# One more iteration between the self-attention projections and their attention, two sets of stacks, and a bias row moved to TensorE

**Profiler page.** One profiled execution on the slowest core, in us unless ns is written; L12 is line 12 of the kernel. 1 busy time (PEld: TensorE's weight loads), 2 busy tenths in 40 slices (PEclk: granted clock), 3 DMA queues, 4 the chain that ended last, 5 costly groups with the idle time before them and its releaser, 6 DMA issues.

```text
span 1003.0 us, 17049 instructions
## 1 busy us (share of the span) xinstructions
PE 748.8 (75%) x5784; PEld 535.8 (53%) x5784; DVE 558.5 (56%) x1198; ACT 449.8 (45%) x844; POOL 505.5 (50%) x588
## 2 busy tenths in 40 slices
PE   5848877979768668575689898998987866677770
PEld 3714454546445425344375767575756755566660
DVE  7456578687796776878455656564853423101101
ACT  1324645537345254252447565655564432233330
POOL 1111565856758677566264545554448684215104
PEclk8958888979899788796799999998998887788985
DMA  3635555555455252343756464655266374356532
GB/s 132 168 95 176 159 149 159 153 178 171 123 168 150 90 166 77 102 135 96 235 151 202 149 193 151 183 163 182 71 225 202 117 217 139 107 166 196 167 99 58
DMA packets 141109, 150.87 MB, mean 150 GB/s; under 512 B 17230, under 2 KB 114526, under 8 KB 141022
## 3 DMA queue, kind: packets, MB, share of 16 engines
q1 hardware_dynamic: 121646, 134.04, 44.5%
q0 software_dynamic: 4096, 8.40, 2.9%
q10 hardware_dynamic: 15280, 7.34, 2.6%
HBM read 98.93 MB, written 50.40 MB: 149 GB/s over the span
## 4 chain that ended last, share of the span: by engine, by line
PE 43%; DVE 21%; issue 12%; DMA 7%; ACT 6%; POOL 5%; SPq 4%; ACTq 2%; POOLq 0%; DVEq 0%
PE small L608 9%; DVE max_a L1091 6%; PE sums L464 5%; PE small L542 5%; PE big L312 4%; PE big L313 3%; PE big L451 3%; PE big L314 3%; POOL fold_gh L1535 2%; DMA fold_gh<-y_dram,y_slots 2%; DVE one_hot L1226 2%; PE small L528 2%; DVE top_if L1224 1%; DMA k_stack<-parts_dram 1%; DVE fold_gh L1321 1%
## 5 line engine op out<-in xcount | busy, mean ns | idle before, releaser
L807 ACT ACTIVATE probs<-big 128x1024 f32<-128x1024 f32 x112 | 109.1, 1030 | 35.5 <-PE big L451 35.5
L608 PE MATMUL small<-setup_or_hidden 128*128 128x128 f32 x848 | 124.6, 290 | 0.0
L1535 POOL DMA_INDIRECT fold_gh<-y_dram,y_slots x64 | 65.4, 1023 | 115.4 <-DMA y_dram<-key_or_y 80.0
L608 PEld LDWEIGHTS small<-setup_or_hidden 128*128 128x128 f32 x848 | 104.4, 194 | 7.6
L1500 POOL TENSOR_TENSOR buffer<-buffer,rec_b 128x1024 f32<-128x1024 f32 x32 | 60.9, 1903 | 92.9 <-DVE rec_b L1185 92.9
L1091 DVE TENSOR_REDUCE max_a<-big 128x4 f32<-128x1024 f32 x83 | 99.5, 1215 | 9.4 <-PE big L427 9.3
L1525 POOL DMA_INDIRECT xs_dram<-xn,slots x64 | 64.8, 1012 | 58.8 <-DVE slots L1255 43.6
L1492 POOL TENSOR_TENSOR buffer<-buffer,max_b 128x1024 f32<-128x1024 f32 x32 | 60.8, 1901 | 57.0 <-DVE max_b L1169 57.0
L464 PE MATMUL sums<-probs,v_cols 128*32 128x256 f32 x1024 | 81.2, 401 | 5.9 <-ACT probs L807 5.9
L1321 DVE TENSOR_TENSOR fold_gh<-small,fold_gh 128x256 fp32r<-128x256 f32 x53 | 22.1, 419 | 110.5 <-ACT fold_gh L859 110.4
L1468 POOL TENSOR_TENSOR shift<-r_b,mask_neg 128x1024 f32<-128x1024 f32 x32 | 74.9, 2365 | 16.3 <-DVE mask_neg L1115 16.1
(11 more groups left out here) (264 smaller groups left out, 1856.8 us busy)
## 6 DMA issues: line engine op xcount, KB each, us to landing
fold_gh<-w_dram SPq DMA_DIRECT2D x53, 512.0 KB
setup_or_hidden<-w SPq DMA_DIRECT2D x53, 258.0 KB
u_all<-buffer SPq DMA_DIRECT2D x32, 256.0 KB, 3.4
buffer<-a_all SPq DMA_DIRECT2D x16, 512.0 KB, 4.1
r_b<-r_all SPq DMA_DIRECT2D x16, 512.0 KB, 5.4
buffer<-u_all SPq DMA_DIRECT2D x16, 512.0 KB, 6.2
fold_gh<-xs_dram SPq DMA_DIRECT2D x53, 128.0 KB
y_dram<-key_or_y ACTq DMA_DIRECT2D x53, 128.0 KB, 1.9
```

The costliest lines, as they stand in the source:

```text
L608: last = eng.matmul(ps[:, m * D:(m + 1) * D], hidden[t % 2][:, f, m * P:(m + 1) * P], w2_t[t % NW][:, f * D:(f + 1) * D], start=False, sto ...
L807: eng.activation(probs[u % NPROB][:, :, :].rearrange("p h s -> p (h s)"), big.at("key", b, u)[:, :], ACT.Exp, scale=SCALE_A).then_inc(sem[ ...
L1535: eng.indirect_dma_start(yb[b % 2][:, at, :], None, y_dram[GROUP_OF[b]], bass.IndirectOffsetOnAxis(ap=y_slots[:, b, at:at + 1], axis=0), b ...
```

**Timings so far.**

| | before |
|---|---|
| median of 3 runs | 1005.47 us (1002.29 to 1005.77) |
| the profiled execution | 1004.69 us, span 1003.0 us |
| PE busy | 748.8 us (75%) |
| PEld busy | 535.8 us (53%) |
| DVE busy | 558.5 us (56%) |
| ACT busy | 449.8 us (45%) |
| POOL busy | 505.5 us (50%) |
| mean granted TensorE clock | 0.874 |
| DMA traffic | 150.87 MB, mean 150 GB/s |

**Computes.**

```python
# x: (16, 256, 128); ctx: (16, 64, 128); mask: (16, 256, 64)
q, k, v = heads(ln(x) @ Wq.T), heads(ln(x) @ Wk.T), heads(ln(x) @ Wv.T)      # 16 heads of 8
x = x + merge(softmax(q @ k.T / sqrt(8)) @ v) @ W_out.T
q, k, v = heads(ln(x) @ Xq.T + bq), heads(ctx @ Xk.T + bk), heads(ctx @ Xv.T + bv)   # 16 heads of 64
p = where(mask == 0, 0, softmax(where(mask == 0, -1e20, q @ k.T / sqrt(64))))
x = x + merge(p @ v) @ Wo.T + bo
h = ln(x)                                                                    # top 2 of 8 experts
w, e = top_k(h @ w_router.T, 2); w = softmax(w)
x = x + sum over the 2 chosen e of w_e * (gelu(h @ w1[e].T + b1[e]) @ w2[e].T + b2[e])
```

**Patch.** It has six parts.

1. Norm, q and k of a batch run at j+4 in place of j+3, so that one whole iteration lies between them and the attention of the batch. The stacks, their place in DRAM and the transposed input have two copies each; all stacks of a batch are loaded at once, in the iteration before their first use.
2. The row `r` is split into three bf16 rows at the start. TensorE adds it to the cross scores with one matmul of three rows per 512 columns. The broadcast load of `r` and GpSimd's `add_mask` are gone; VectorE adds the mask alone.
3. The router's choice has two operations less on VectorE: the index is compared without a copy to float, and the sum of the two one-hot rows is left to TensorE's `rank`, which has ten matmuls in place of five.
4. The first four units of the value side (the cross-attention values of the first batches) have a buffer each in place of one for all.
5. In the loop over the last tiles, tile t+1 is transposed, copied and split before `up` and `gelu` of tile t. Its `w1` is loaded unsplit (half the bytes) and split by VectorE.
6. The order of the calls in all five streams is changed, and the streams begin at j = -5.

Two sets of stacks, loaded ahead:

```diff
-    xt, xt_hi, xt_lo = sb("xt", [P, S]), sb("xt_hi", [P, S], F32R), sb("xt_lo", [P, S], F32R)
+    xt = [sb(f"xt_{n}", [P, S]) for n in range(2)]
+    xt_hi, xt_lo = sb("xt_hi", [P, S], F32R), sb("xt_lo", [P, S], F32R)
     parts, rest = sb("parts", [P, NPIECE, 2, S], BF16), sb("rest", [P, 2 * S])
     v_cols = sb("v_cols", [P, ST, NH, 32])
-    q_stack, k_stack = sb("q_stack", [P, NH // 2, S], BF16), sb("k_stack", [P, NH // 2, S], BF16)
+    q_stack, k_stack = ([sb(f"{c}_stack_{n}", [P, NH // 2, S], BF16) for n in range(2)] for c in "qk")
...
                 return
             m, h0 = u // 4, 4 * (u % 4)
-            pe.wait_ge(f"stacks_{u % 4 // 2}", 64 * (b + 1))
+            pe.wait_ge(f"stacks_{b % 2}", 64 * (b // 2 + 1))
             ps = big.take(pe, "max", b, u)
             for k in range(4):
                 at, rows = PLACE[k], slice(k % 2 * HALF, k % 2 * HALF + ROWS)
-                last = eng.matmul(ps[:, at * S:(at + 1) * S], q_stack[rows, (h0 + k) // 2, m * P:(m + 1) * P],
-                                  k_stack[rows, (h0 + k) // 2, :], start=True, stop=True)
+                last = eng.matmul(ps[:, at * S:(at + 1) * S], q_stack[b % 2][rows, (h0 + k) // 2, m * P:(m + 1) * P],
+                                  k_stack[b % 2][rows, (h0 + k) // 2, :], start=True, stop=True)
             last.then_inc(sem["max_ps"], 1)
...
-        for j in range(-4, NB + 3):
-            l, a, bb, d, c = j + 3, j + 2, j + 1, j, j - 1
+        for j in range(-5, NB + 3):
+            l, a, bb, d, c = j + 4, j + 2, j + 1, j, j - 1
...
         def keep_xt(b):
             if not inside(b):
                 return
-            ac.wait_ge("v_ps", b)
+            ac.wait_ge("v_ps", b - 1)
             ac.wait_ge("turn_x", b + 1)
-            eng.activation(xt[:, :], small.at("turn_x", b)[:, 0:S], ACT.Copy).then_inc(sem["xt"], 1)
+            eng.activation(xt[b % 2][:, :], small.at("turn_x", b)[:, 0:S], ACT.Copy).then_inc(sem["xt"], 1)
...
         def store_parts(b):
             if not inside(b):
                 return
-            for g in range(2):
-                sp.wait_ge(f"stacks_{g}", 64 * b)
+            sp.wait_ge(f"stacks_{b % 2}", 64 * (b // 2))
+            sp.wait_ge("parts_out", 96 * b)
             sp.wait_ge("part2", b + 1)
             to = 0
             for n in range(NPIECE, 0, -1):
-                eng.dma_start(parts_dram[0, to:to + n].rearrange("k p s -> p k s"), parts[:, 0:n, 0, :]).then_inc(
+                eng.dma_start(parts_dram[b % 2][0, to:to + n].rearrange("k p s -> p k s"), parts[:, 0:n, 0, :]).then_inc(
...
-        def load_stacks(b, g):
-            if not inside(b):
-                return
-            pairs = slice(4 * g, 4 * g + 4)
+        def load_stacks(b):
+            if not inside(b):
+                return
             sp.wait_ge("const_k_ones", 2)
-            sp.wait_ge("key_sc", 8 * (b - 1) + 4 * (g + 1))
+            sp.wait_ge("key_sc", 8 * (b - 1))
             sp.wait_ge("parts_out", 96 * (b + 1))
             for half in range(2):
                 for c, stack_ in ((0, q_stack), (1, k_stack)):
                     eng.dma_start(
-                        stack_[half * HALF:half * HALF + ROWS, pairs, :],
-                        parts_dram[c].rearrange("k (d a half) s -> half (k d) a s", d=DK, half=2)[half][:, pairs]).then_inc(
-                        sem[f"stacks_{g}"], 16)
+                        stack_[b % 2][half * HALF:half * HALF + ROWS, :, :],
+                        parts_dram[b % 2][c].rearrange("k (d a half) s -> half (k d) a s", d=DK, half=2)[half]).then_inc(
```

The row on TensorE, and no `add_mask`:

```diff
-            ve.wait_ge("shift", 2 * (b + 1))
+            ve.wait_ge("mask", b + 1)
+            for k in range(2):
+                ve.wait_ge(f"u_out_{k}", 64)
             ve.wait_ge("xs_ps", 2 * b + m + 1)
             eng.tensor_tensor(s_b[:, m, :, :], big.at("xs", b, m)[:, :].rearrange("p (h t) -> p h t", h=NX),
-                              shift[:, m, :, :], ALU.add).then_inc(sem["masked"], 1)
+                              mask_neg[:, m, :].unsqueeze(1).to_broadcast([P, NX, T2]), ALU.add).then_inc(
+                sem["masked"], 1)
             ve.wait_ge("masked", 2 * b + m + 1)
             eng.tensor_reduce(max_b[:, m, :], s_b[:, m, :, :], AX.X, ALU.max).then_inc(sem["max_b"], 1)
...
+            pe.wait_ge("r_in", 16 * (b + 1))
             ps = big.take(pe, "xs", b, m)
+            r_rows = slice(b % 2 * HALF, b % 2 * HALF + NPIECE)
             for k in range(2):
                 cols = slice(k * 512, (k + 1) * 512)
+                eng.matmul(ps[:, cols], ones_b[r_rows, :], r_t[r_rows, cols], start=True, stop=False)
                 last = three_passes(ps[:, cols], x2t_hi[:, m * P:(m + 1) * P], x2t_lo[:, m * P:(m + 1) * P],
-                                    a_hi[:, cols], a_lo[:, cols])
+                                    a_hi[:, cols], a_lo[:, cols], start=False)
             last.then_inc(sem["xs_ps"], 1)
...
-        def add_mask(b):
-            if not inside(b):
-                return
-            po.wait_ge("masked", 2 * b)
-            po.wait_ge("r_in", 16 * (b + 1))
-            po.wait_ge("mask", b + 1)
-            for m in range(ST):
-                eng.tensor_tensor(shift[:, m, :, :], r_b[:, :, :],
-                                  mask_neg[:, m, :].unsqueeze(1).to_broadcast([P, NX, T2]), ALU.add).then_inc(
-                    sem["shift"], 1)
-
...
             sp.wait_ge("a_lo", b)
             eng.dma_start(a_b, a_all[b]).then_inc(sem["a_in"], 16)
-            sp.wait_ge("r_out", 16)
-            sp.wait_ge("shift", 2 * b)
-            eng.dma_start(r_b[:, :, :].rearrange("p h t -> p (h t)"), r_all[b].partition_broadcast(P)).then_inc(
-                sem["r_in"], 16)
+            sp.wait_ge("r_out", 16 * NPIECE)
+            sp.wait_ge("xs_ps", 2 * (b - 1))
+            sp.wait_ge("r_in", 16 * b)
+            eng.dma_start(r_t[b % 2 * HALF:b % 2 * HALF + NPIECE, :], r_all[:, b, :]).then_inc(sem["r_in"], 16)
```

The router's choice and rank:

```diff
-            ve.wait_ge("choose_step", 4 * b + 1)
+            ve.wait_ge("choose_step", 2 * b + 1)
             for m in range(ST):
                 last = eng.max_index(top_i[:, m, :], top_v[:, m, :], logits[:, m, :])
             last.then_inc(sem["choose_step"], 1)
-            ve.wait_ge("choose_step", 4 * b + 2)
-            eng.tensor_copy(top_if[:, :, :], top_i[:, :, 0:2]).then_inc(sem["choose_step"], 1)
-            ve.wait_ge("choose_step", 4 * b + 3)
-            eng.tensor_tensor(one_hot[:, b, :, :, :].rearrange("p m k e -> p (m k) e"),
-                              iota8[:, :].unsqueeze(1).to_broadcast([P, 2 * ST, NE]),
-                              top_if[:, :, :].rearrange("p m k -> p (m k)").unsqueeze(2).to_broadcast([P, 2 * ST, NE]),
-                              ALU.is_equal).then_inc(sem["choose_step"], 1)
-            ve.wait_ge("choose_step", 4 * b + 4)
-            ve.wait_ge("rank", b)
-            eng.tensor_tensor(chosen[:, :, :], one_hot[:, b, :, 0, :], one_hot[:, b, :, 1, :], ALU.add).then_inc(
+            ve.wait_ge("choose_step", 2 * b + 2)
+            eng.tensor_tensor(one_hot[:, b, :, :, :], iota8[:, :].unsqueeze(1).unsqueeze(1).to_broadcast([P, ST, 2, NE]),
+                              top_i[:, :, 0:2].unsqueeze(3).to_broadcast([P, ST, 2, NE]), ALU.is_equal).then_inc(
                 sem["chosen"], 1)
...
-            eng.matmul(ps[:, 0:NE], earlier[:, :], chosen[:, 0, :], start=True, stop=True)
-            eng.matmul(ps[:, NE:2 * NE], ones_b[:, :], chosen[:, 0, :], start=True, stop=False)
-            eng.matmul(ps[:, NE:2 * NE], earlier[:, :], chosen[:, 1, :], start=False, stop=True)
-            eng.matmul(ps[:, 2 * NE:3 * NE], ones_b[:, :], chosen[:, 0, :], start=True, stop=False)
-            eng.matmul(ps[:, 2 * NE:3 * NE], ones_b[:, :], chosen[:, 1, :], start=False,
-                       stop=True).then_inc(sem["rank"], 1)
+            steps = [(0, earlier, 0), (1, ones_b, 0), (1, earlier, 1), (2, ones_b, 0), (2, ones_b, 1)]
+            for n, (to, w, m) in enumerate(steps):
+                for k in range(2):
+                    last = eng.matmul(ps[:, to * NE:(to + 1) * NE], w[:, :], one_hot[:, b, m, k, :],
+                                      start=(k == 0 and (n == 0 or steps[n - 1][0] != to)),
+                                      stop=(k == 1 and (n + 1 == len(steps) or steps[n + 1][0] != to)))
+            last.then_inc(sem["rank"], 1)
```

The units of the value side:

```diff
-    key_unit, value_unit = [key_or_y[:, :], buffer0[:, 3, :]], buffer0[:, 2, :]
+    key_unit = [key_or_y[:, :], buffer0[:, 3, :]]
+    value_unit = [buffer0[:, 2, :], buffer1[:, 0, :], buffer1[:, 1, :], fold_w[:, 0:1024], buffer0[:, 2, :]]
...
-            ve.wait_ge(f"u_out_{(n + 1) % 2}", 32 * ((n + 1) // 2))
+            if n >= 4:
+                ve.wait_ge(f"u_out_{(n + 1) % 2}", 32 * ((n + 1) // 2))
             ve.wait_ge("val_ps", n + 1)
-            eng.tensor_tensor(value_unit, big.at("value_side", n)[:, :], u_bias[:, n % 2, :],
+            if n == 4:
```

(155 more changed lines are left out.)

186 lines of the change are left out of this document (87 added, 99 removed).

**Outcome.** Run time went down by 5.7%.

The changed kernel takes 946.6 us (median of 8 runs, 943.67 to 950.59) against 1004.15 us for the kernel before (8 runs, 1002.17 to 1005.77); the ratio is 0.943, 95% interval 0.941 to 0.945. Faster, and within half a microsecond of the 947 us forecast. That it came so close is luck: the experiments show that several terms of that sum were wrong and cancelled.

The account below looks back on a forecast made before the run. The prediction held that no engine bounds the middle, the chain hopping between TensorE and VectorE. It summed 1005 - 12 - 32 - 8 - 28 + 10 + 6 = 941 us, took a little back to 947 us, range 915 to 982 us.

Parts of the forecast that it names:

- What bounds the batches: Middle of the kernel: no engine bounds it, TensorE busy 188 of 240 us, VectorE 184, the chain hopping between them.
- The start: Value side at the start: a buffer each ends three VectorE waits for a store, about 4 us each, 12 us less.
- the term for work added: Added work: 10 us for the row's matmuls, about 6 us for five tiny matmuls a batch and one more starting iteration.
- GpSimd's additions and the choice: Batch chain: GpSimd's additions (4.7 us) and the index copy (1.7 us) leave; counted 2 us a batch, 32 us less.
- The added matmuls: Cross scores: 64 row matmuls at 0.3 us each, 19 us of TensorE, about half counting, 10 us more.
- The stacks: Batches: stacks loaded an iteration ahead end the occasional wait for them, 8 us less.
- The rival on the other side: Batches: new order puts tight steps behind other batches' work, each iteration grows 5 us, 1030 us; slower given 0.05.
- The last loop: Last loop: TensorE waits 38.6 us for the next tile's split; splitting ahead of the matmuls saves about 28 us.
- one wait that uncovers another: Whole kernel: a little taken back as an ended wait uncovers another, from 941 to 947 us.

**Why the time came out as predicted, and the reasons did not.**

The main cause of the 57 us (61 us between the two profiled executions), in two halves. In the last loop, over 18 expert tiles, each tile is now transposed and split ahead of the matmuls of the one before: the loop takes 83.7 us in place of 115.0, and with that order undone it takes 117.0 again. In the batches (661.9 us before, 631.9 after) the gain comes from the router's shorter choice, worth 23 us alone and 20 us when taken from the changed kernel, and from the new order of the calls together with the distance of two iterations, worth 45 us together; the row on TensorE eats part of it.

**What bounds the batches.** The prediction said: no engine. Wrong; the average hid two stages. From the attention output to the transpose of the maxima VectorE is busy for 21.4 of 22.2 us, and in the scores behind it TensorE is for 16.1 of 17.6 us. The router's two operations, dropped from the first stage, showed in the end with 23 us.

**The start, forecast 12 us less.** 0.9 us measured. The waits for the store of the single value buffer are gone, 15.6 us in three before. But the start gained new work: with the row alone in the kernel before, the first attention output comes 5.0 us later (86.1 against 81.1 us), as VectorE splits the row into three pieces first (3.8 us); and distance and order cost 4.2 us against a kernel with the old ones (76.0 and 80.2). By difference the rest of the change brought 10.1 us there, near the 12 forecast; how the buffers alone would do was not tried. What failed is the term for work added, which had nothing for the splitting.

**GpSimd's additions and the choice, forecast 32 us less.** The term took one passage of the chain for all. In the chain of the kernel before, the additions stand in three of 16 batches, with 11.0 us in all (4.7 us at 100 us), and the copy with 14.5 us in all. What removing the additions is worth by itself was not tried; with the row moved to TensorE the kernel is 31 us slower, so no gain shows. The choice alone brought 23 us, 1.4 us a batch. The operations it drops handle 4 and 16 elements for each partition, and yet took up to 1.77 and 2.28 us, because a running GpSimd operation held them up: one copy and the comparison behind it ran beside GpSimd operations of 2.35 and 1.90 us and ended within 0.05 us of them. The Trainium skill (SBUF — State Buffer, "Who interferes with whom") says that a cast in a two-port mode, or a VectorE operation with both inputs in SBUF, shares a port pair with GpSimd and that whoever comes second waits in full. The trace agrees: all 21 of these operations that took over 0.2 us ended within 0.06 us of a GpSimd operation.

**The added matmuls, forecast 10 us.** Mis-sized. 0.3 us was assumed for each, 19 us in all; three rows by 512 columns hold TensorE for 0.53 us at the lower granted clock, and an fp32 matmul behind them has 0.80 us in place of 0.63. By the timeline the row adds about 32 us of TensorE time over the 16 batches. That about half of it counts was nearly right for the changed kernel, where 17 us go when they are left out; in the old kernel moving the row cost 31 us, 25 of them in the batches. The Trainium skill (TensorE: Matmul & The Clock Gate, "Why this matters for your kernels") says that a matmul with a quarter of the rows takes as long as a full one; the trace agrees for three rows, 0.60 us beside 0.63 us of a full fp32 one of the same width.

**The stacks, forecast 8 us less.** The largest error. The wait itself was read about rightly (TensorE waited 11.4 us for the stacks in the batches before), but the distance was taken as an end of that wait, and the new order was given nothing. The distance is what makes the new order pay. With the new order at distance one the kernel takes 1046.84 us, as 13.3 us of store and load stand between the pieces and the first maxima, and TensorE waits 53.7 us for the stacks in the batches with tiles; there, in four of six batches, the store was also issued 8 to 18 us after its pieces were ready, behind tile loads in SyncE's queue, so with the store at another place the order might cost less, which was not tried. With the distance and the old order it takes 975.59 us, with neither 991.87, with both 946.6: 16 us for the distance alone (27 in the batches, less 9 at the start), 29 us for the order once the distance is there.

**The rival on the other side.** A new order that makes each iteration longer, as the tight steps stand behind other work, was named, with 1030 us. With the distance undone the kernel did take 1047 us, but by another way: TensorE waited for the stacks. The rival did not say that it hangs on the distance.

**The last loop, forecast 28 us less.** 31.4 us measured. The size was right, the account half: the 38.6 us of waits read for it held one of 8.6 us that lies ahead of the loop; of TensorE's 29.9 us of idle time in it 17.4 us went, since a wait for the loads (12.3 us in 9) took the place of the old one; the other 14.0 us are the same matmuls at a granted clock of 0.99 in place of 0.87, now that the loop pauses less. And the order needs the smaller loads of w1: with the weights loaded as two halves the loop takes 95.9 us, 12.2 more; the smaller loads with the old order take 117.0, no gain at all.

**The sum.** Its total was right by luck. Forecast less start 12, additions and choice 32, stacks 8, loop 28, and 16 more for work added, 6 for one wait that uncovers another. Measured one by one: choice 23 less, row 31 more, loop 31 less, distance and order 45 less. These add to 68 less from 1004, 936 us, and the changed kernel is at 947; the remaining 11 us belong to what wasn't tried by itself (the stacks in two sets loaded in one piece, the value buffers) and to effects of the parts on each other. With the old order and distance one, all the other parts together have 24.5 us more in the batches than the kernel before, where row and choice alone (25.2 more and 23.8 less) nearly cancel; the wait for the stacks takes about half of this: 23.2 us there against 11.4 before, and none at distance two. That it grew because all stacks are now loaded at once is likely but only argued, since before the first maxima needed half of them.

**What to carry to other kernels.**

Cut a pipelined kernel at the hand-over between its stages before saying what bounds it, and price a change in the stage where it acts. A tiny copy or addition on VectorE beside long GpSimd operations can cost the rest of the GpSimd operation, so dropping it can be worth far more than its elements say. Moving an addition from GpSimd, which had time left (busy 233 of 359 us), to TensorE was a loss here. Look, too, at what stands ahead of a store in its queue. More distance between stages and a tighter order of the calls should be tried together, since here the order alone cost 55 us, the distance alone gave 16, and both gave 45.

**What the runs showed of the hardware that was not expected.**

- A bf16 matmul of 3 rows by 512 columns takes 0.384 us at the higher granted clock and 0.60 us at the lower, where an fp32 one of 128 rows and that width takes 0.40 and 0.63 us, and the fp32 matmul right behind it has 0.80 us in place of 0.63 us at the lower clock.
- The router's copy, comparison and sum on VectorE, 4 to 32 elements for each partition, took 0.17 to 0.19 us when not held up, and up to 2.28 us beside a GpSimd operation, with which they then ended.
- In a loop that does the same matmuls, TensorE's busy time fell from 85.1 to 71.1 us as its idle time fell from 29.9 to 12.5 us: the granted clock of the stretch rose from 0.87 to 0.99. With the weights loaded as two halves it lies between (idle 18.1 us, busy 77.8, clock 0.90), with the old order and the smaller loads it is back where it was (29.8, 87.2, 0.84). The lower of the two levels is 1.2 GHz, the upper 2.4 GHz, so less waiting paid twice here.
